# Gated cross-attention and top-2 experts on one core: flat probability blocks, V placed by DMA, a rearranged fill

### What does this kernel compute?

```python
xn = layernorm(x)
q = (xn @ Wq).reshape(b, 256, 4, 64);  k, v = split(ctx @ Wkv)
q, k = rms_norm(q, qn_w), rms_norm(k, kn_w)
attn = softmax(einsum('bqhd,bkhd->bhqk', q, k) / sqrt(64))
x = x + tanh(g_xattn) * (einsum('bhqk,bkhd->bqhd', attn, v) @ Wfc + fc_b)
# router: top 2 of 8 experts for each token, kept up to the capacity
z = layernorm(x)
w, idx = softmax(top2(z @ Wr.T))
x = x + tanh(g_ffn) * sum_k(w_k * keep_k * (z @ We[idx_k]))
```

### What does the change do?

Probabilities: `probs` is padded from 308 to 384 columns, and each tile is transposed in three flat blocks of 128 columns, whatever head they hold. V is split into high and low parts in `v_nat`, and then six DMA transfers per pair put it into `vf`, four blocks of 128 rows whose rows match the flat probability rows (`V_BLOCKS` names the block's chunk and pair of heads; the rest is zero). Attention takes two blocks for each pair of heads.

q's norm: mean and power -1/2 are done in two halves.

Fill: in the first round the second half of q and the transposes of q and k are done in one slot, and the first expert weight is converted in the second round; VectorE converts the expert weights in eight pieces; the first two expert chunks of pair 0 come before the transposes of the probabilities of pair 1, whose filler products go; thirty products of the identity run at the very start.

```diff
--- before.py
+++ after.py
@@ -36,8 +36,23 @@
 HK = H * LK
+PC = -(-HK // P)
 SPLIT_TERMS = ((0, 0), (0, 1), (1, 0))
 BIG = 3.0e38
+
+
+V_BLOCKS = ((0, 0), (1, 0), (1, 1), (2, 1))
+
+
+def v_pieces():
+
+    for h in range(H):
+        row = h * LK
+        while row < (h + 1) * LK:
+            c = row // P
+            end = min((h + 1) * LK, (c + 1) * P)
+            yield V_BLOCKS.index((c, h // 2)), row - c * P, row - h * LK, end - row, h
+            row = end
@@ -126,7 +141,8 @@
-        vz = sb("vz", [LK, 2, BP, KC, 2 * P], F32R)
+        v_nat = sb("v_nat", [LK, 2 * BP, D], F32R)
+        vf = sb("vf", [P, 2 * BP, len(V_BLOCKS), P], F32R)
         qT = sb("qT", [P, KC, TOK])
@@ -134,10 +150,10 @@
         s_bias = sb("s_bias", [P, T, H])
-        probs = sb("probs", [P, T, HK])
+        probs = sb("probs", [P, T, PC * P])
         p_sum = sb("p_sum", [P, T, H])
         p_inv = sb("p_inv", [P, T, H])
-        pT = sb("pT", [LK, 2, BP, H, SUB, P], F32R)
+        pT = sb("pT", [P, 2, BP, PC, SUB, P], F32R)
         oT = sb("oT", [P, 2, KC, TOK], F32R)
@@ -220,6 +236,8 @@
         v_lo = sig("v_lo", BP)
+        V_PIECES = list(v_pieces())
+        v_put = sig("v_put", len(V_PIECES), 16)
         k_ss_done = sig("k_ss_done", BP + 1)
@@ -231,8 +249,8 @@
         qT_done = sig("qT_done", SUB)
-        q_ve_done = sig("q_ve_done", 1)
-        q_r_done = sig("q_r_done", 1)
+        q_ve_done = sig("q_ve_done", SUB)
+        q_r_done = sig("q_r_done", SUB)
         s_ps = sig("s_ps", T)
@@ -292,12 +310,11 @@
-        def v_heads(b):
-            return kv_bank[b][0:LK, D:2 * D].rearrange("k (m j d) -> k m j d", m=KC, j=2)
-
-        def vz_heads(part, b):
-            return vz[:, part, b].rearrange("k m (c d) -> k m c d", d=DH)[:, :, 0:4:3, :]
-
+        def v_cols(b):
+            return kv_bank[b][0:LK, D:2 * D]
+
+        def p_chunks(t):
+            return s_bank[t][:, 0:PC * P].rearrange("p (c q) -> p c q", c=PC)
@@ -315,7 +332,7 @@
-        ZEROS, BIAS_G, SETUP_V = 2, 3, 4
+        ZEROS, BIAS_G, SETUP_V = 3, 4, 5
@@ -380,6 +397,16 @@
+            def put_v(f):
+
+                sp.wait_ge(v_lo.sem, v_lo.at(f))
+                sp.sem_inc(waits_alone, 1)
+                sp.wait_ge(o_ps.sem, o_ps.before(f))
+                sp.sem_inc(waits_alone, 1)
+                for block, row, k, n, h in V_PIECES:
+                    sp.dma_start(vf[row:row + n, :, block, (h % 2) * DH:(h % 2 + 1) * DH].bitcast(F32),
+                                 v_nat[k:k + n, :, h * DH:(h + 1) * DH].bitcast(F32)).then_inc(v_put.sem, 16)
+
             def store(pair, b):
@@ -390,10 +417,17 @@
                     load(ahead)
+                if f:
+                    put_v(f)
                 store(m, 0)
...
-            pipeline(sp, lambda: load(Pair(0, 2)), step)
+            def fill():
+                put_v(Pair(0, 0))
+                load(Pair(0, 2))
+                put_v(Pair(0, 1))
+
+            pipeline(sp, fill, step)
             for b in range(BP):
@@ -438,15 +472,16 @@
-            def q_rsqrt(f):
-                pool.wait_ge(q_ve_done.sem, q_ve_done.at(f))
-                pow_m_half(q_r[:].rearrange("p t h -> p (t h)"), q_ve[:], T * H, P
+            def q_rsqrt(f, i):
+                pool.wait_ge(q_ve_done.sem, q_ve_done.at(f, i + 1))
+                half = slice(i * SUB * H, (i + 1) * SUB * H)
+                pow_m_half(q_r[:].rearrange("p t h -> p (t h)")[:, half], q_ve[:, half], SUB * H, P
                            ).then_inc(q_r_done.sem, 1)
...
                 pool.wait_ge(p_inv_done.sem, p_inv_done.at(f, t + 1))
-                pr = probs[:, t].rearrange("p (h k) -> p h k", k=LK)
+                pr = probs[:, t, 0:HK].rearrange("p (h k) -> p h k", k=LK)
                 nc.gpsimd.tensor_tensor(pr, pr, p_inv[:, t].unsqueeze(2).to_broadcast([P, H, LK]), ALU.mult
@@ -480,7 +515,8 @@
                     make_xb(f, 0)
-                    q_rsqrt(f)
+                    q_rsqrt(f, 0)
+                    q_rsqrt(f, 1)
                     make_xb(f, 1)
@@ -576,8 +614,8 @@
                                      ).then_inc(k_sq_done.sem, 1)
-                act.wait_ge(o_ps.sem, o_ps.before(f))
-                copy(vz_heads(0, b), v_heads(b)).then_inc(v_hi.sem, 1)
+                act.wait_ge(v_put.sem, v_put.before(f))
+                copy(v_nat[:, b], v_cols(b)).then_inc(v_hi.sem, 1)
@@ -613,8 +651,7 @@
                 act.wait_ge(o_ps.sem, o_ps.before(f))
-                copy(pT[:, 0, t // SUB, :, t % SUB], s_bank[t][0:LK, :].rearrange("k (h q) -> k h q", h=H)
-                     ).then_inc(pT_hi.sem, 1)
+                copy(pT[:, 0, t // SUB, :, t % SUB], p_chunks(t)).then_inc(pT_hi.sem, 1)
@@ -730,13 +767,18 @@
                         weights_hi([1])
-                    slot(k, None, None, f, xn_made=True)
+                    if k not in (6, 7, 8):
+                        slot(k, None, None, f, xn_made=True)
                     if k == 4:
...
                         weights_hi(range(UNGATED, FRONT_WEIGHTS))
-                    if k == 8:
+                    if k == 5:
+                        q(f, 0)
+                        q(f, 1)
+                        q_part(f, 0)
+                        k_part(f)
+                        q_part(f, 1)
                         ln1(g)
-                        weights_hi([FRONT_WEIGHTS])
                     if k == 13:
@@ -748,7 +790,7 @@
                 kv(f, 1)
-                weights_hi([FRONT_WEIGHTS + 1])
+                weights_hi([FRONT_WEIGHTS, FRONT_WEIGHTS + 1])
                 q(f, 1)
@@ -781,7 +823,8 @@
             dve.memset(kd[:].rearrange("p b c d e -> p (b c d e)"), 0.0).then_inc(setup_v, 1)
-            dve.memset(vz[:].bitcast(F32).rearrange("p a b c d -> p (a b c d)"), 0.0).then_inc(setup_v, 1)
+            dve.memset(vf[:].bitcast(F32).rearrange("p a b c -> p (a b c)"), 0.0).then_inc(setup_v, 1)
+            dve.memset(probs[:, :, HK:PC * P], 0.0).then_inc(setup_v, 1)
@@ -803,6 +846,15 @@
                                                        op1=ALU.subtract).then_inc(stage_used, 1)
+
+            def expert_lo(k, ep):
+
+                n = FRONT_WEIGHTS + k
+                dve.wait_ge(hi_ready, n + 1)
+                pair = slice(ep * 2 * D, (ep + 1) * 2 * D)
+                nc.vector.scalar_tensor_tensor(out=we[:, 1, k, pair], in0=stage[:, 1 - k, pair],
+                                               scalar=tanh_g[:, 1:2], in1=we[:, 0, k, pair].bitcast(F32),
+                                               op0=ALU.mult, op1=ALU.subtract).then_inc(stage_used, 1)
@@ -863,7 +915,7 @@
                 dve.wait_ge(v_hi.sem, v_hi.at(f, b + 1))
-                lo(vz_heads(1, b), v_heads(b), vz_heads(0, b)).then_inc(v_lo.sem, 1)
+                lo(v_nat[:, BP + b], v_cols(b), v_nat[:, b]).then_inc(v_lo.sem, 1)
                 if b == BP - 1:
@@ -885,11 +937,12 @@
-            def q_mean(f):
-                dve.wait_ge(q_ss_done.sem, q_ss_done.at(f))
+            def q_mean(f, i):
+                dve.wait_ge(q_ss_done.sem, q_ss_done.at(f, i + 1))
                 dve.wait_ge(q_r_done.sem, q_r_done.before(f))
                 dve.wait_ge(exp_done.sem, exp_done.before(f))
-                nc.vector.tensor_scalar(q_ve[:], q_ss[:], 1.0 / DH, EPS, ALU.mult, ALU.add
+                half = slice(i * SUB * H, (i + 1) * SUB * H)
+                nc.vector.tensor_scalar(q_ve[:, half], q_ss[:, half], 1.0 / DH, EPS, ALU.mult, ALU.add
                                         ).then_inc(q_ve_done.sem, 1)
@@ -898,7 +951,7 @@
                 dve.wait_ge(s_max_done.sem, s_max_done.at(f, t + 1))
-                dve.wait_ge(q_r_done.sem, q_r_done.at(f))
+                dve.wait_ge(q_r_done.sem, q_r_done.at(f, t // SUB + 1))
                 nc.vector.scalar_tensor_tensor(out=s_bias[:, t], in0=s_max[:, t], scalar=-1.0, in1=q_r[:, t],
@@ -908,8 +961,8 @@
                 dve.wait_ge(pT_hi.sem, pT_hi.at(f, t + 1))
-                lo(pT[:, 1, t // SUB, :, t % SUB], s_bank[t][0:LK, :].rearrange("k (h q) -> k h q", h=H),
-                   pT[:, 0, t // SUB, :, t % SUB]).then_inc(pT_lo.sem, 1)
+                lo(pT[:, 1, t // SUB, :, t % SUB], p_chunks(t), pT[:, 0, t // SUB, :, t % SUB]
+                   ).then_inc(pT_lo.sem, 1)
@@ -1054,13 +1107,14 @@
                         q_sums(f, 0)
+                        q_mean(f, 0)
                     chunk(k, m, p)
...
                     q_sums(f, 1)
-                    q_mean(f)
+                    q_mean(f, 1)
                 if k == 8:
@@ -1105,18 +1159,20 @@
                 for k in range(SLOTS):
-                    slot(k, None, None, f)
+                    if k not in (6, 7, 8):
+                        slot(k, None, None, f)
                     if k == 2:
...
                     if k == 5:
+                        q_sums(f, 0)
+                        q_mean(f, 0)
                         ln1(g)
-                    if k == 8:
+                        q_sums(f, 1)
```

(41 more changed lines are left out.)

### What does the profiler show before the change?

One profiled execution on the slowest core, in us unless ns is written; L12 is line 12 of the kernel. 1 busy time (PEld: TensorE's weight loads), 2 busy tenths in 40 slices (PEclk: granted clock), 3 DMA queues, 4 the chain that ended last, 5 costly groups with the idle time before them and its releaser, 6 DMA issues. The chain is left out here.

```text
span 1421.8 us, 26736 instructions
## 1 busy us (share of the span) xinstructions
PE 1387.9 (98%) x8222; PEld 1158.1 (81%) x8222; DVE 1020.2 (72%) x3018; ACT 924.2 (65%) x2600; POOL 769.1 (54%) x915
## 2 busy tenths in 40 slices
PE   5799999999999999999999999999999999999998
PEld 4688888888888888888888888888888888888876
DVE  5667767677767777767777767777767777777764
ACT  6656677666677666677666676666676666677652
POOL 4335555555555555555555555555564655554644
PEclk9899999999999999999999999999999999999999
DMA  5000100110000110100110101110100100101000
GB/s 151 20 9 27 35 20 23 36 35 28 35 16 27 35 36 28 35 11 33 35 35 28 35 8 36 35 35 27 35 9 35 35 35 27 35 9 36 15 16 23
DMA packets 29071, 43.61 MB, mean 31 GB/s; under 512 B 4672, under 2 KB 12288, under 8 KB 28928
## 3 DMA queue, kind: packets, MB, share of 16 engines
q1 hardware_dynamic: 28928, 41.90, 8.7%
HBM read 25.11 MB, written 16.78 MB: 29 GB/s over the span
## 5 line engine op out<-in xcount | busy, mean ns | idle before, releaser
L315 PE MATMUL bkM<-we,x2T 128*128 128x512 f32 x3072 | 799.1, 401 | 1.2 <-DVE acc_v L1014 1.0
L315 PEld LDWEIGHTS bkM<-we,x2T 128*128 128x128 f32 x3072 | 554.4, 188 | 133.7 <-ACT a_out L647 13.2
L647 ACT ACTIVATE a_out<-bkM,gate 128x256 f32<-128x256 f32 x512 | 216.5, 480 | 184.9 <-PE bkM L315 184.9
L1014 DVE SCALAR_TENSOR_TENSOR acc_v<-bkM,gate,acc_v 128x256 f32<-128x256 f32 x384 | 184.9, 482 | 107.1 <-PE bkM L315 95.6
L463 POOL TENSOR_TENSOR a_sum<-a_sum,a_out 128x256 f32<-128x256 f32 x256 | 189.0, 738 | 57.9 <-ACT a_out L647 21.4
L450 POOL TENSOR_TENSOR probs<-probs,p_inv 128x308 f32<-128x308 f32 x128 | 91.7, 717 | 174.3 <-DVE p_inv L907 174.3
L419 POOL TENSOR_TENSOR rstd<-ve,minus_half 128x4 f32<-128x4 f32 x64 | 65.2, 1019 | 162.1 <-DVE ve L820 161.9
L419 POOL TENSOR_TENSOR q_r<-q_ve,minus_half 128x16 f32<-128x16 f32 x32 | 95.3, 2977 | 100.4 <-DVE q_ve L892 100.4
L552 ACT ACTIVATE xn<-x_sb,shift,rstd 128x256 f32<-128x256 f32 x128 | 66.7, 593 | 92.5 <-DVE shift L829 92.5
L419 POOL TENSOR_TENSOR k_r<-k_ve,minus_half 77x8 f32<-77x8 f32 x32 | 52.4, 1636 | 133.7 <-DVE k_ve L869 133.7
L1014 DVE SCALAR_TENSOR_TENSOR acc_v<-bkM,gate,x 128x256 f32<-128x256 f32 x128 | 61.6, 481 | 60.7 <-PE bkM L315 59.3
(11 more groups left out here) (175 smaller groups left out, 2779.0 us busy)
## 6 DMA issues: line engine op xcount, KB each, us to landing
x_sb<-in_x SPq DMA_DIRECT2D x32, 512.0 KB, 3.8
out<-y SPq DMA_DIRECT2D x64, 256.0 KB, 2.0
ctx_sb<-in_ctx SPq DMA_DIRECT2D x32, 154.0 KB
stage<-in_L_ffn_We SPq DMA_DIRECT2D x2, 1024.0 KB, 5.9
stage<-in_L_xattn_Wkv SPq DMA_DIRECT2D x1, 512.0 KB, 5.9
stage<-in_L_xattn_Wq SPq DMA_DIRECT2D x1, 256.0 KB, 6.1
stage<-in_L_xattn_Wfc SPq DMA_DIRECT2D x1, 256.0 KB, 4.2
bias_bc<-in_L_xattn_fc_b SPq DMA_DIRECT2D x1, 128.0 KB, 5.4
```

The costliest lines, as they stand in the source:

```text
L315: mm = nc.tensor.matmul(out, l, r, start=(i == 0), stop=(i == len(terms) - 1))
L647: ins = nc.scalar.activation(a_out[:, t % 2, (e // 4) * 2 + i], bkM[1][:, i * D:(i + 1) * D], ACT.Copy, scale=gate[:, m.parity, t, e:e + 1])
L1014: nc.vector.scalar_tensor_tensor(out=acc_v[:, t], in0=bkM[0][:, i * D:(i + 1) * D], scalar=gate[:, m.parity, t, e:e + 1], in1=src, op0=ALU ...
```

### What were the times without the change?

| | before |
|---|---|
| time, median of 3 runs | 1421.86 us (1421.46 to 1422.28) |
| profiled execution: time, span | 1423.5 us, 1421.8 us |
| TensorE matmul busy | 1387.9 us, 98% |
| VectorE, ScalarE, GpSimd busy | 72%, 65%, 54% |
| granted TensorE clock, mean | 0.992 |
| granted clock 20 to 30, 30 to 40, 60 to 70, 70 to 80 us | 0.83, 0.69, 0.77, 0.83 |
| TensorE busy in the first 10 us, and from 30 to 40 us | 0.74 us, 5.64 us |

### What happened to the run time?

Faster: a run takes 1.3% less time than it did.

The kernel after takes 1402.41 us, the median of four runs (1401.03 to 1404.44), against 1421.66 us before: a ratio of 0.9867, 95% interval 0.9855 to 0.988, so 19.3 us or 1.3% faster. Its profiled execution took 1401.25 us with a span of 1399.5 us.

The account below looks back on a forecast made before the run. The prediction took TensorE to bound the loop and chains through all engines the fill. Savings of 12.9 us in the loop, 5.3 and 3.5 in the fill's two rounds sum to 21.7, giving 1400.2 us; range 1394 to 1408.

Parts of the forecast that it names:

- Step 1: Loop: TensorE sets the pace, so twelve transposes instead of sixteen, 107 ns each, save 0.43 us per pair, 12.9 us in all.
- Step 2: Loop: ScalarE and VectorE evict 384 columns instead of 512, which only adds slack to the wait ahead of attention.
- Step 3: q's norm power in two halves: costs GpSimd a little and TensorE nothing.
- Step 4: Fill: moved weight conversions and q's second half save 5.3 us in the first round, earlier expert chunks 3.5 in the second.
- Step 5: Start of the kernel: the thirty identity products only fill a wait; no term in the sum.
- The way to be slower: V's six scattered transfers delay attention or a store 1 us in each of 30 pairs, fill gains nothing: 1439 us; slower 0.02.

### Why was the prediction right, and where its reasons were wrong?

The prediction was 1400 us, 1394 to 1408, faster: the kernel took 1402.4 us instead of 1421.7 (ratio 0.9867, interval 0.9855 to 0.988). The sum was about right and its largest term stood on the wrong cause.

**The main cause.** Of some 21 us between the two traces, 13.7 are the loop, whose period went from 42.78 to 42.32 us, and 7.5 are the fill. In the loop of the kernel before two engines arrived together at the start of attention: TensorE, behind the transposes, and VectorE, behind the low parts of the transposed probabilities. The change made both shorter. VectorE's subtraction that makes a low part became 384 columns wide instead of 512, and this is more than half of the loop's gain: with these widened to 512 again (beside a fourth transpose per tile, which alone leaves the period at 42.33) the period is 42.59 and the kernel takes 1413.4 us instead of 1404.8.

**Step 1: TensorE sets the pace, so four transposes fewer at 107 ns give 0.43 us per pair, 12.9 us.** The size fits the 13.7 us by chance; as a term of the sum the step is wrong. With sixteen transposes the period was 42.33 us, with twelve 42.32. The transposes did run with no idle time around them, and that was what I argued from. A row without a bracketed wait showed only that TensorE had work for that moment. Shortly behind them attention needs VectorE's second low part, which ended 0.10 us ahead of it, before and after alike; products taken out ahead of such a meeting lengthen the wait at it. With twelve transposes the waits appeared: 0.14 us for GpSimd's scaling of the fourth tile and 0.17 us more ahead of attention.

It holds the other way too. Before, attention started 1.49 us after the expert chunk ahead of it, and 1.48 us in the run with sixteen transposes, where TensorE came last and did not wait, so narrower low parts alone would have given about 0.01 us: TensorE had to get shorter as well. Two things did that, the four transposes and the norm's halves, with which the four chunks ahead of the transposes take 5.78 to 5.80 us instead of 5.98 to 5.99. With either one missing the period is 42.33. With both missing I estimate 42.56: the run with the norm in one piece (42.33 us, of which 0.19 are a wait at attention) and 0.42 us for four transposes. No run left out both.

**Step 2: ScalarE's and VectorE's narrower evictions only give slack to a wait that has almost none.** I had read the tightness rightly (low part done near 719.5 us, attention at 719.57) and drawn the wrong conclusion. A wait that ends with no slack on an engine that has run without a break for 7.4 us is where the path goes. Two low parts of 0.60 us became two of 0.47; that is 0.25 us per pair in the trace and 0.26 in the run that widened them again.

**Step 3: the norm power in halves costs GpSimd a little and TensorE nothing.** True of the loop beside twelve transposes: in one piece the period was the same, 42.33. Beside sixteen it would not be, by the estimate above. In the fill nothing clear is shown: the kernel took 1405.5 us with one piece, against 1402.4, with runs that overlap, but two profiled executions with the same 17.1 us at half clock, one with one piece and one with halves, lay 0.9 us apart.

**Step 4: the fill's rounds, 5.3 and 3.5 us.** The first round: attention of pair 0 started 4.5 us earlier although its first product started 4.3 us later, so 8.8 us came out of the stretch between them, more than the 5.3 forecast. The second: from there to the third expert chunk of pair 0, with which the loop begins, 38.05 us instead of 41.05, so 3.0 for 3.5. With the old order in both rounds the time was 1406.8 us, 4.4 more, of which 2.1 to 2.3 are left against an execution whose first products ran at the same half clock. A part of the first round is clock: before, 20.5 us of the fill ran at the half clock of 1.2 GHz, each time after gaps in TensorE's work, such as 2.2 us ahead of a transpose; after, 6.8 us.

**Step 5: the products at the start only fill a wait.** Wrong, and the term that was left out of the sum. They stand in TensorE's order ahead of the context transposes, whose data came at 3.9 us, and run until 11.38. So the fill as a whole gave 8.8 and 3.0 less 4.3 us, the 7.5 above, where 8.8 were forecast. ScalarE has these transposes' copy ahead of its first weight conversion, so the whole start waits. Without them the kernel took 1399.5 us (ratio 0.9841, 0.9827 to 0.9856): they cost 2.9 us, more than the error of the forecast. With the same products put behind the context transposes it took 1400.0 us.

**The way to be slower, a wait for the six transfers of V, did not come.** They are issued from 722.95 us on, the issues take 5.23 us, and attention that reads them starts at 747.16, right behind VectorE's low part.

**GpSimd beside VectorE.** I charged VectorE's conversion of an expert weight with the delay of the scaling in the softmax. The trace of the kernel before, GpSimd, bears it out:

```profile
24.65 2.90 POOL L419 TENSOR_TENSOR q_r<-q_ve,minus_half 128x16 f32<-128x16 f32 x1 [2.36 <-DVE q_ve L892]
...
32.94 4.03 POOL L450 TENSOR_TENSOR probs<-probs,p_inv 128x308 f32<-128x308 f32 x3 [0.88 <-DVE p_inv L907]
...
55.70 5.01 POOL L419 TENSOR_TENSOR q_r<-q_ve,minus_half 128x16 f32<-128x16 f32 x1 [0.43 <-DVE q_ve L892]
```

The same power took 2.90 us with no such conversion beside it and 5.01 beside a VectorE conversion of 2.35 us that began at 55.60; three scalings of 0.70 us took 4.03 us beside the one of 2.32 us at 32.77. The Trainium skill, "GPSIMD Engine Reference", Key points, says that GpSimd shares its SBUF interfaces with VectorE and contends with VectorE's instructions that have two SBUF inputs; by that rule, which these conversions meet, the trace agrees.

**What stays open.** Of the loop's 0.46 us per pair, 0.26 is VectorE's width. The other 0.2 lies on TensorE between the start of attention and the four chunks ahead of the transposes (33.48 us before, 33.29 after). It is neither the number of transposes nor the halves of the power, whose stretch comes later, nor the rows of the attention products (when these read only 77 of the 128 rows, the period was 42.34). The trace puts 0.09 of it in the two attention groups (2.94 to 2.84 us) and the rest in differences of 0.01 to 0.02 us over many groups; no run isolates a cause. ScalarE's narrower high parts were not tried alone, and VectorE's width was tried with the norm in halves only.

### What carries over to other kernels?

An engine that is busy for 98% of the span can still meet another at one point in each round. Look for the last instruction of the other engine that waited, and see whether it then runs without a break into the meeting, and whether the busy engine waits there. If both arrive together, as here within 0.01 us, shortening either alone gives nothing, and shortening both gives what the later one allows: 0.43 us of transposes stood against 0.26 us on VectorE, and the 0.26 counted. Products that are to keep the clock up belong behind the first real work in the engine's order, not ahead of it: in order they hold back whatever arrives while they run. Here they were worth leaving out altogether: 1399.5 us without them, 1400.0 behind the context transposes, 1402.4 ahead of these.

### What did the runs show of the hardware?

Half clock at the start is not always in the granted clock of the rows: it reads 1.00 from 10 to 20 us in the trace of before, yet the six k and v products at 10.22 us took 2.84 us where in the trace of after, behind the thirty products at the start, they took 1.61. These start products did not always help. With them ahead, the same six took 1.61 and 1.63 us in the profiled executions of the kernel after and of the one with sixteen transposes. They took 2.84 in four others: the norm power in one piece, the low parts at the old width, attention over 77 rows, the old fill order. There the granted clock does show it, 0.50 to 0.54 from 15 to 18 us, behind a wait of 2.72 us of TensorE. That may be what spreads the times: runs of the kernel after fell at 1401.0 and 1401.3, and at 1403.6 and 1404.4 us; without the start products all four lay within 1.5 us. Only the one at 1401.3 was profiled. The Trainium skill, "TensorE: Matmul & The Clock Gate", What's actually happening, says that the number of slow products at a kernel's start varies from run to run; the traces here, of kernels with the same start, agree, and show it even behind 9.1 to 9.7 us of products.
